# Routed experts of a four-level gated model: order of stores, weight loads, gathers, routing steps and norms

**Trace summary.** How to read it: one execution, slowest core, us unless ns; L and a number is a source line. 1 busy time by engine, 2 the same in 40 slices (tenths; PEclk the granted TensorE clock), 3 DMA queues, 4 the chain that set the end, 5 groups by cost and what they waited for, 6 DMA issues and landing times. The chain is left out here.

```text
span 899.4 us, 12378 instructions
## 1 busy us (share of the span) xinstructions
PE 634.2 (71%) x4221; PEld 469.1 (52%) x4222; DVE 465.8 (52%) x1218; ACT 366.4 (41%) x1043; POOL 230.7 (26%) x297
## 2 busy tenths in 40 slices
PE   2133479858678999866888558648989688467980
PEld 2031235636442232226778245548988578466980
DVE  6977933366777777542412586742103578431121
ACT  4101023346413577745546445413334567134550
POOL 1013020023130000122551352353630533213113
PEclk9575689978898899997999667868999989767986
DMA  9100006300098000214787300006877000036961
GB/s 358 76 0 1 0 1 208 138 4 1 10 250 163 2 2 2 106 52 142 217 254 222 118 9 1 1 29 184 274 231 235 23 1 2 12 111 199 297 184 55
DMA packets 54244, 93.91 MB, mean 104 GB/s; under 512 B 5526, under 2 KB 38099, under 8 KB 53859
## 3 DMA queue, kind: packets, MB, share of 16 engines
q1 hardware_dynamic: 51110, 86.83, 31.2%
q0 software_dynamic: 3072, 6.30, 2.3%
HBM read 78.72 MB, written 16.78 MB: 106 GB/s over the span
## 5 line engine op out<-in xcount | busy, mean ns | idle before, releaser
L1395 DVE COPY YT<-PS 128x128 f32<-128x128 f32 x90 | 25.7, 291 | 190.8 <-PE PS L1767 136.5
L1767 PE MATMUL PS<-RINGW,BIG 128*128 128x128 f32 x720 | 104.4, 292 | 23.2 <-ACT BIG L902 13.4
L1767 PEld LDWEIGHTS PS<-RINGW,BIG 128*128 128x128 f32 x720 | 95.3, 206 | 25.5 <-ACT BIG L902 16.8
L1758 PE MATMUL PS<-BIG,RINGW 128*128 128x128 f32 x720 | 104.4, 291 | 5.4 <-issue 4.5
L1758 PEld LDWEIGHTS PS<-BIG,RINGW 128*128 128x128 f32 x720 | 95.6, 206 | 8.1 <-issue 7.4
L1467 DVE TENSOR_REDUCE MX<-PS 128x2 f32<-128x1024 f32 x64 | 78.5, 1226 | 24.1 <-PE PS L1993 22.2
L902 ACT ACTIVATE BIG<-PS,RINGW 128x128 f32<-128x128 f32 x240 | 68.5, 372 | 54.3 <-PE PS L1758 41.6
L1684 PE MATMUL PS<-BIG 128*128 128x128 f32 x400 | 62.5, 313 | 27.8 <-DVE TMP L1527 17.5
L626 POOL DMA_INDIRECT rows<-XH,RG x48 | 47.3, 986 | 116.8 <-DVE RG L1354 104.2
L1684 PEld LDWEIGHTS PS<-BIG 128*128 128x128 f32 x400 | 57.0, 222 | 36.5 <-issue 29.7
L655 POOL DMA_INDIRECT BIG<-rows,RG x48 | 46.1, 961 | 102.1 <-DMA rows<-YT 90.2
(11 more groups left out here) (323 smaller groups left out, 1213.7 us busy)
## 6 DMA issues: line engine op xcount, KB each, us to landing
RINGW<-up SPq DMA_DIRECT2D x90, 514.0 KB
RINGW<-up SPq DMA_DIRECT2D x16, 512.0 KB
rows<-YT SPq DMA_DIRECT2D x90, 64.0 KB
scratch<-RINGW SPq DMA_DIRECT2D x12, 384.0 KB, 4.1
Wt<-wpack SPq DMA_DIRECT2D x1, 2960.5 KB
BIG<-rows SPq DMA_DIRECT2D x6, 448.0 KB, 5.2
rows<-up SPq DMA_DIRECT2D x2, 1216.0 KB, 9.0
BIG<-scratch SPq DMA_DIRECT2D x2, 1024.0 KB
```

The lines of the kernel that those rows point to most:

```text
L1758: ins = mm(PS[:, 1 + n % 2, ch * P:(ch + 1) * P], RINGW[:, ring_slot(base + n), ch * P:(ch + 1) * P], XT[g % 2][:, (i % 4) * P:(i % 4 + 1) ...
L1767: ins = mm(PS[:, 3 + n % 2, 0:D], HBLK[n % 2][:, ch, :], RINGW[:, ring_slot(base + n), F + ch * D:F + (ch + 1) * D], start=(ch == 0), stop ...
```

**Timings so far.**

| what | us |
|---|---|
| median of 3 runs (lowest, highest) | 897.76 (897.73, 903.3) |
| the profiled execution, its own time | 901.28 |
| its span | 899.4 |
| mean granted clock of TensorE in it | 0.833 of full speed |

**Task.**

```python
x = x + tanh(g_xattn[i]) * xattn_i(layernorm(x), ctx)      # i = 0..3
x = x + tanh(g_ffn[i])   * ffn_i(layernorm(x))
# ffn_1: self-attention with 16 heads, x1 = layernorm(x + attn, g1, be1), then
#        return layernorm(x1 + top2_of_8_experts(x1), g2, be2)
# ffn_2: top 2 of 9; the ninth expert is gate * x.  ffn_3: top 2 of 8, with biases.
# one expert: gelu(x @ w1 + b1) @ w2 + b2, 128 -> 512 -> 128, result times its gate
```

**Patch.**

- **SP.** The store of block n goes ahead of the weight load for block n + 6. The six first loads of the next stage go behind all 30 stores and a wait for the gathers of half 1 (`returned1`).
- **POOL.** The 8 gathers of half 1 are issued in one go at the head of the cross stage, with the first norm right behind them; they stood between the multiplications of the first four units. Those four units are now multiplied on DVE (`OWN_NORMS = 4`). The norm of half 1 at a routed stage's start stands behind 2 of the 8 dispatches (stages 2 and 3; it was behind 4) or behind 6 (stage 1; it was behind all 8).
- **Routing.** In stages 2 and 3, ranks and slots of half 1 move from block 1 to ahead of the blocks. The picks of half 0 move one step on, behind a tail. The gates are split off (`route_gates`) and put behind the slots. In stage 1 attention output, turn, logits, picks and ranks of half 0 stand one to two steps earlier.
- **PE.** Spare products stand ahead of the blocks: 12 in stage 1; 8, 2, 7 and 5 in stages 2 and 3, around the turn, logits and ranks of half 1.
- **Outer norm of level 1.** g2 and be2 are scaled by the gate once (`scale_out`, which also adds be2 to X), and `out_add` is two sets of four scalar_tensor_tensor in place of four tensor_scalar (L1008), two of gain and one add.
- **Tables.** Half 0 comes back at blocks 20, 22, 24 (stage 1), 21, 23 (2), 23 (3) in place of 24 and on; NEXT_AT 26 (28), PREPARE_AT 4 (6), HOOK_AT 4 and 2 (5 and 4), TURN_STEP 5 for k = 3 (6), VW_AT 17 (18).

```diff
@@ the tables
-        RETURN_AT, ROWS_AT = 24, {1: 11, 2: 9, 3: 9}
+        RETURN_AT, ROWS_AT = {1: (20, 22, 24), 2: (21, 23), 3: (23,)}, {1: 11, 2: 9, 3: 9}
+        OWN_NORMS = 4
-        HOOK_AT = {1: 0, 2: 5, 3: 4}
-        TURN_STEP = {1: 2, 2: 7, 3: 6}
+        HOOK_AT = {1: 0, 2: 4, 3: 2}
+        TURN_STEP = {1: 2, 2: 7, 3: 5}
@@ SP, the loop over blocks
-                    if n + RING < 3 * ALL:
-                        load_block(n + RING)
                     if i == ROWS_AT[k]:
                         load_rows(k, 1)
                     sp.wait_ge(sem("block_copied"), n + 1)
                     b, m = i // BLOCKS, i % BLOCKS
                     sp.dma_start(rows[b][m * P:(m + 1) * P, :], YS[n % 4]).then_inc(sem(f"block_stored{n % 4}"), 16)
+                    if i + RING < ALL:
+                        load_block(n + RING)
+                if k < 3:
+                    sp.wait_ge(sem("returned1"), 16 * 2 * HT * k)
+                    for n in range(ALL * k, ALL * k + RING):
+                        load_block(n)
@@ POOL, cross_units
                     if k > 1 and u == 0:
                         stored(k - 1, 1)
-                        bring(k - 1, 1, range(0, 3))
+                        bring(k - 1, 1)
+                        ln(1, k == 3)
+                    if k > 1 and u < OWN_NORMS:
+                        continue
                     pool.wait_ge(sem("x_sum_ready"), UNITS0[k] + u + 1)
                     s = x["sc"][u % 4][:, 0:UK].rearrange("p (h k) -> p h k", h=8)
                     nc.gpsimd.tensor_tensor(s, s, bc(REC[:, u % 4, :], C, 2), ALU.mult).then_inc(sem("x_p_normed"), 1)
-                    if k > 1 and u < 3:
-                        bring(k - 1, 1, range(3 + 2 * u, min(5 + 2 * u, 2 * HT)))
@@ POOL, stage 1
-            dispatch_first(1, False)
-            ln(1)
+            pool.wait_ge(sem("slots_known"), 1)
+            for t in range(HT):
+                dispatch(1, 0, t)
+                if t == 2:
+                    ln(1)
@@ DVE, cross_tiles
+                        if k > 1 and u < OWN_NORMS:
+                            dve.wait_ge(sem("x_sum_ready"), UNITS0[k] + u + 1)
+                            v.tensor_tensor(a, a, bc(REC[:, u % 4, :], C, 2), ALU.mult).then_inc(sem("x_p_normed"), 1)
...
                     if k > 1 and s == ROUTE_AT:
                         route_shift(k, 0)
+                    if k > 1 and s == ROUTE_AT + 1:
                         route_picks(k, 0)
                     if k > 1 and s == ROUTE_AT + 3:
                         route_slots(k, 0)
+                    if k > 1 and s == units + 5:
+                        ln_stats(1, X)
+                        route_gates(k, 0)
+                        next_apply(1)
@@ DVE, blocks
                 if k > 1:
                     route_shift(k, 1)
                     route_picks(k, 1)
+                    route_slots(k, 1)
+                    route_gates(k, 1)
@@ DVE, level 1
+            def scale_out():
+
+                for name in ("g2", "be2"):
+                    st.do(v.tensor_scalar(r(name), r(name), TG[:, 5:6], None, ALU.mult))
+                for b in range(B):
+                    st.do(v.tensor_tensor(X[:, half(b), :], X[:, half(b), :], bc(r("be2"), HT, 1), ALU.add))
...
-                add_to_x(b, XH[:, half(b), :], 5)
+                dve.wait_ge(sem("ln_rstd"), norms[0])
+                for t in range(HT * b, HT * b + HT):
+                    ins = v.scalar_tensor_tensor(out=XH[:, t, :], in0=ACC[:, t, :], scalar=MV[:, t, 0:1], in1=r("g2"),
+                                                 op0=ALU.subtract, op1=ALU.mult)
+                st.do(ins)
+                for t in range(HT * b, HT * b + HT):
+                    ins = v.scalar_tensor_tensor(out=X[:, t, :], in0=XH[:, t, :], scalar=RS[:, t, 0:1], in1=X[:, t, :],
+                                                 op0=ALU.mult, op1=ALU.add)
+                st.do(ins)
@@ PE, ahead of the blocks
-                if k > 1:
+                if k == 1:
+                    keep_busy(3, 12)
+                else:
+                    keep_busy(3, 8)
                     turn(m, 1, XH, "xh_ready", norms)
+                    keep_busy(3, 2)
                     half_logits(k, 1, m)
+                    keep_busy(3, 7)
+                    half_ranks(k, 1)
+                    keep_busy(3, 5)
                 rows_turn(0)
                 first(0)
```

More of the change, by code:

```diff
@@ L648, in stored, with bring @@
                     pool.wait_ge(sem(f"block_stored{n % 4}"), 16 * (n // 4 + 1))
-            def bring(k, b, which):
-                for n in which:
+            def bring(k, b):
+                for n in range(2 * HT):
                     t, i = n // 2, n % 2
@@ L1303, in route_picks @@
                 gc, gm, gr = (a[:, half(b), 0:n] for a in (GC, GM, GR))
-                order, scale = c(f"order{n}"), G2[:, half(b)]
+                order = c(f"order{n}")
                 st.do(v.memset(ro.ones, 1.0))
```

90 lines of the change are left out of this document (41 added, 49 removed).

**Outcome.**

| | median us | lowest to highest | runs |
|---|---|---|---|
| before | 900.53 | 897.73 to 909.45 | 4 |
| changed | 879.43 | 876.81 to 880.79 | 4 |

What follows compares the result with a forecast made beforehand. No engine bounds the kernel throughout; chains of small steps over five engines at the seams between stages set the time. Terms 16 + 7.4 + 7 + 5.5 - 1.2 + 2 = 36.7; 901.28 - 36.7 - 3.5 = 861.1 us, own range 850 to 872.

Steps and rivals of the forecast that it cites:

- Start of the blocks of stages 2 and 3: Seams into these blocks: tail ahead of picks and spare products holding PE's clock save 16 us (5.3 + 5.7 + 2.5 + 2.5).
- they are on no path: Heads of stages 2 and 3: the 22 spare products, 9.9 us, finish before the rows and so delay nothing.
- End of the blocks of stage 1: Outer norm of half 0 begun at block 20 removes PE waits of 2.04 and 3.44 us and clock loss; saves 7.4 us.
- Start of cross 2: Head of cross 2: earlier uncut gathers and the folded norm, less multiplications on DVE, save 7 us; bounds 3 and 10.
- Start of cross 3: Head of cross 3: earlier hooks and uncut gathers save 5.5 us; bounds 2 and 8.
- take most of both: Cross 3: earlier hooks and uncut gathers remove most of combine's 3.86 us gather wait and PE's 6.63 us idle.
- Start of stage 1: Head of stage 1's blocks: norm ahead of the last two dispatches waits for statistics; loses 1.2 us; bounds -3 and +2.5.
- The stalls: Inside the blocks: less overlap of indirect DMAs with weight loads in stage 3 saves 2 us, a fifth of 9.9.
- The stores were the stalls: Rival: copies wait only because stores stand behind loads, so all six stalls go; 827 us, or 844 with half; chance 0.15.
- The stall moves and grows: Rival: the second dispatch meets loads at the head of stages 2 and 3, stalling again; 873 us; chance 0.17.
- Late loads starve the ring: Rival: weight loads now wait for copy and store, so PE stands for them at six places; 906 us; chance 0.04.
- The change doesn't do what it says: Rival: spare products don't hold the clock (+5) and the seams give half (+17); 883 us; chance 0.09.

Runs made afterwards that it cites:

- experiment 3: The changed kernel without its spare products ahead of the blocks; ratio 0.971 to the kernel before.
- Experiment 9: The changed kernel with at most one POOL indirect DMA a block (stage 1's second dispatch stays a burst), half 0 combined at blocks 24 to 26; 854.87 us, ratio 0.948.
- 10: The changed kernel with stage 1's norm behind all eight dispatches and DVE's multiplications in cross 2 alone; 865.64 us, ratio 0.962 to the kernel before.
- 12: The changed kernel with stage 1's norm last, DVE multiplications in cross 2 alone, spaced indirect DMAs, and a pause in stage 1's second dispatch; 855.06 us, ratio 0.954.
- experiment 2: The changed kernel with POOL multiplying all units again behind its gathers (OWN_NORMS = 0); ratio 0.972 to the kernel before.
- experiment 5: The changed kernel with ranks and slots of half 1 back at block 1 in stages 2 and 3; ratio 0.980 to the kernel before.
- experiment 6: The changed kernel with weight loads of stages 2 and 3 held back until the second dispatch is over; ratio 0.987 to the kernel before.
- experiment 1: The changed kernel with stage 1's norm of half 1 behind all eight dispatches, as before the change; ratio 0.967 to the kernel before.
- 7: The changed kernel with every weight load but the first six cut to 8 of 1028 columns; ratio 0.972 to the kernel before.
- experiment 8: The changed kernel with POOL's indirect DMAs replaced by as many plain ones of the same 64 KB, tokens unsorted; ratio 0.928 to the kernel before.
- experiment 4: The changed kernel with SP's weight load for block n + 6 ahead of the store of block n again; ratio 0.968 to the kernel before.
- experiment 11: The changed kernel with the next stage's six first weight loads back beside the last six stores, store still first; ratio 0.972 to the kernel before.

**Why the prediction was right and wrong.**

The sign, the range and most of the places were right; 14.7 us of the 36.7 didn't come.

- **Start of the blocks of stages 2 and 3, +16: measured 14.9.** 8.7 in stage 2 (forecast 7.8) and 6.2 in stage 3 (forecast 8.2). The step "they are on no path" may be wrong for stage 3: the rows come 0.2 to 1.8 us earlier without the spare products (experiment 3 against the kernels that have them).
- **End of the blocks of stage 1, +7.4: measured 7.5.** Experiment 9, which combines late again, gives 7.1 back.
- **Start of cross 2, +7: measured 4.8.** The number is partly luck, since the place was wrong. The gathers did come sooner (2.6 us behind the last copy, 4.4 before; forecast 2), and the own multiplication was sized rightly (0.80 us, 0.83 forecast). But the sum added up savings of DVE ahead of its tail, and the tail came only 0.2 us sooner: the hooks one step earlier put the next apply and a further unit in front of it, which the sum had at nothing. The 4.6 us came behind it, from an applied norm that PE no longer waits for and from the clock, and kernels in which the clock came back later gained 1.8 to 2.1 in all (10, 12).
- **Start of cross 3, +5.5: measured -2.1.** The largest miss. The step that failed is "take most of both": the wait for the gathers (3.86 us) is gone, but PE's 6.63 us became 6.22, and the eighth maximum came only 0.8 us sooner. The sum also left out the four multiplications that it had charged to cross 2, but experiment 2 doesn't show that they cost anything here (27.2 us without them, 26.7 with). The other 2.9 us are the clock: behind the wait of 2.76 us PE's 8 records took 2.07 us and not 1.16. Where it stayed up with the same code (5, 6), cross 3 took 59.9 and 59.6 us, a gain of 1.1 and 1.4. What holds the head of cross 3 is open.
- **Start of stage 1, -1.2: measured -3.5.** Of these 1.2 lie ahead of the last maximum of the self-attention and vary from kernel to kernel; from there on it is -2.3. The direction and the reason (norm behind late statistics, dispatches behind the norm) hold, by experiment 1. By the same count the slots came 1.7 us earlier, near the 1.5 forecast (first dispatch at 28.9 us for 30.6). The size that was off is the statistics: they came 1.3 us later and not 0.6 (38.8 us for 37.5), with `route_gates` and `scale_out` ahead of `heads_out(7)`.
- **The stalls, +2: measured 0.5** (1.3 - 4.0 + 3.3). The number is near by luck, the reason was wrong, and the terms vary by more than it: blocks 2 alone take 60.6 to 67.1 us. I wrote that 8 indirect DMAs stall the others when weight loads run beside them, and took the share of overlap as the measure. Experiments 6 and 7 stall without those loads; 8 is free of stalls with all of them, and 9 in stages 2 and 3. The rule of the Trainium skill that I set against the store's gain (page "DMA: Bandwidth & Descriptors", section "Queues, rings and completion order") came out on the right side as far as the order goes: it gave nothing that can be measured. That stores' notices waited for gathers isn't what the stalls show, since `block_out` came last in each of them.
- **The rivals.** "The stores were the stalls" is refuted by experiment 4, and by the semaphores in the trace of before. "The stall moves and grows": stage 2 came out 4.0 longer, which is within its variation, and with the second dispatch moved back it stays as long (experiment 5). "Late loads starve the ring": PE waited for a weight load once, 0.37 us. "The change doesn't do what it says" has a grain of truth in stage 1, where 12 spare products end 5.4 us before the rows and hold nothing.

**What to carry to other kernels.**

Read a stall from who moves again and when, before giving it a cause: here five waits of DVE ended at one fixed distance behind POOL's last indirect DMA, with the store's notice there and PE's still missing, and that pointed past the stores and loads. Issue indirect DMAs with gaps rather than in one go where other engines are busy with blocks; that was worth some 22 to 25 us, more than the whole change. And before you give a difference of a stretch to an edit, look at the same stretch in kernels that are alike there, and in which half of it the difference lies: cross 3 fell by 2.4 us with the multiplications moved away from DVE, and by 3.2 and 3.5 in two kernels that kept them.

**What the runs showed of the hardware.**

- During a burst of eight indirect DMAs from POOL (9.8 us to issue) PE, ACT, DVE and SP stand together inside the blocks, from about its fifth DMA until 2.7 us after its eighth has started. They don't with eight plain DMAs of the same size (4.3 us), nor with eight indirect ones 1.8 us apart. At the seams, where SP has nothing to store or load, bursts run with no such wait. ACT and DVE wait for increments of PE's products, and SP for DVE; why PE's come late isn't shown. Instructions that are fetched late would fit PE's idle "issue", but the longest wait of PE before the change (6.67 us, until 821.48) has no packet of either instruction queue beside it: one starts at 805.76 and the next at 824.50.
- The spread from run to run may go with these bursts: 0.06 us between the two runs without any (experiment 8), 3.0 to 12.2 us over three or four runs of a kernel with them. Two runs are few, and experiments 9 and 12, with most bursts broken up, still spread by 6.1 and 10.2 us.
- Deferring six loads of 514 KB brought the first gather, which waits for the last stores, 2.3 us forward (experiment 11).
- With the same instructions and the same wait of 2.76 us ahead of them, eight records took 1.16 us in some kernels and 2.07 in others: the granted clock behind it was 1.0 in experiment 6 and 0.51 in the changed kernel.
